# Routing of a mixture of experts: the last token block by row tile, inputs and rests scattered as two tensors

**Trace summary.** One profiled execution on the slowest core, in us unless ns is written; L12 is line 12 of the kernel. 1 busy time (PEld: TensorE's weight loads), 2 busy tenths in 40 slices (PEclk: granted clock), 3 DMA queues, 4 the chain that ended last, 5 costly groups with the idle time before them and its releaser, 6 DMA issues.

```text
span 774.7 us, 11612 instructions
## 1 busy us (share of the span) xinstructions
PE 645.9 (83%) x4427; PEld 614.7 (79%) x4427; DVE 485.1 (63%) x1018; ACT 328.2 (42%) x709; POOL 282.9 (37%) x335
## 2 busy tenths in 40 slices
PE   4999865999999958498998889999797724899994
PEld 3998844999999958487887778889797624899994
DVE  5677653657657487348969492955818450677773
ACT  4455432536353415456470605234042212767561
POOL 0115442637463671213407271240602061034444
PEclk9999986999999979799999999999997955999998
DMA  7354318900000000200000000000120038244731
GB/s 270 102 171 131 108 30 267 210 1 1 1 1 1 1 0 1 82 1 1 24 33 1 1 0 1 1 1 1 41 96 1 1 122 288 93 170 166 252 100 62
DMA packets 30661, 54.91 MB, mean 71 GB/s; under 512 B 5680, under 2 KB 22832, under 8 KB 29328
## 3 DMA queue, kind: packets, MB, share of 16 engines
q1 hardware_dynamic: 28224, 46.71, 19.3%
q0 software_dynamic: 2384, 7.49, 2.6%
HBM read 38.43 MB, written 15.77 MB: 70 GB/s over the span
## 4 chain that ended last, share of the span: by engine, by line
PE 58%; DVE 21%; issue 5%; POOL 5%; ACT 5%; DMA 3%; SPq 1%; ACTq 0%; POOLq 0%
PE ps L1362 12%; PE ps L1363 11%; PE ps L1364 11%; PE ps L1522 8%; PE ps L1556 7%; DVE t_rope L872 5%; PE ps L1506 3%; DVE s_att L888 2%; DVE work_a L751 1%; DVE soft_small L891 1%; DVE soft_small L896 1%; DVE xn_rows L802 1%; POOL wff_lo L566 1%; PE ps L1590 1%; DMA x_raw<-in_x 1%
## 5 line engine op out<-in xcount | busy, mean ns | idle before, releaser
L596 POOL TENSOR_TENSOR a_lo<-work_b,a_hi 128x384 fp32r<-128x384 f32 x64 | 70.8, 1113 | 74.7 <-ACT a_hi L1173 74.6
L1522 PE MATMUL ps<-s_att,v_spread 128*128 128x96 f32 x512 | 64.1, 289 | 12.9 <-issue 10.4
L1522 PEld LDWEIGHTS ps<-s_att,v_spread 128*128 128x128 f32 x512 | 63.1, 205 | 13.5 <-issue 13.5
L1362 PE MATMUL ps<-wtok_hi,xa_hi 128*128 128x256 f32 x192 | 59.6, 310 | 10.9 <-DVE xa_lo L708 8.6
L1180 ACT ACTIVATE work_b<-ps,vecs 128x384 f32<-128x384 f32 x64 | 37.2, 582 | 68.8 <-DVE work_b L825 27.9
L1506 PEld LDWEIGHTS ps<-q_att,k_spread 128*128 128x128 f32 x512 | 62.3, 192 | 1.3
L1506 PE MATMUL ps<-q_att,k_spread 128*128 128x96 f32 x512 | 61.5, 273 | 0.0
L831 DVE TENSOR_TENSOR work_b<-work_b 128x384 f32<-128x384 f32 x60 | 38.3, 639 | 31.9 <-ACT work_b L1180 31.9
L1362 PE MATMUL ps<-wff_hi,a_hi 128*128 128x256 f32 x192 | 54.4, 283 | 2.8 <-POOL a_lo L596 2.8
L1364 PE MATMUL ps<-wtok_hi,xa_lo 128*128 128x256 f32 x192 | 54.7, 285 | 0.0
L1363 PE MATMUL ps<-wtok_lo,xa_hi 128*128 128x256 f32 x192 | 54.6, 285 | 0.0
(11 more groups left out here) (244 smaller groups left out, 1896.8 us busy)
## 6 DMA issues: line engine op xcount, KB each, us to landing
xs<-zero_row SPq DMA_DIRECT2D x2, 3072.0 KB, 24.2
x_raw<-in_x SPq DMA_DIRECT2D x11, 512.0 KB, 3.8
w_even<-in_wexp SPq DMA_DIRECT2D x4, 1024.0 KB, 6.5
w_even<-in_wexp SPq DMA_DIRECT2D x8, 512.0 KB, 5.4
w_odd<-in_wexp SPq DMA_DIRECT2D x4, 1024.0 KB, 6.6
rest_rows<-xs SPq DMA_DIRECT2D x8, 387.0 KB, 3.5
xs_rows<-xs SPq DMA_DIRECT2D x8, 384.0 KB, 4.2
wtok_raw<-in_wtok SPq DMA_DIRECT2D x4, 512.0 KB, 5.8
```

Of the source, the lines that this page charges most:

```text
L596: nc.gpsimd.tensor_tensor(al[:, c % 4, :], accB[:, c % 4, :], ah[:, c % 4, :].bitcast(F32), ALU.subtract).then_inc(FB["lo_ready"], 1)
L1362: mm(dst, w[0], x[0], start=first, stop=False, skip_group_check=mixed)
L1522: ins = mm(ps[:, 4 + 2 * n + hp, b * 96:(b + 1) * 96], vC[:, 4 * q + b, hp * P:(hp + 1) * P], src, start=True, stop=True)
```

**Old kernel.**

- time, median of 3: 776.76 us (776.35 to 777.83)
- the profiled execution: 776.54 us, its span 774.7 us
- granted TensorE clock, mean of the span: 0.932
- PE, PEld: 645.9 us (83%), 614.7 us (79%)
- DVE, ACT, POOL: 485.1 us (63%), 328.2 us (42%), 282.9 us (37%)
- PE busy and clock, 602 to 616 us: 13.22 of 14.00 us, 1.00
- PE busy and clock, 616 to 626 us: 4.25 of 10.00 us, 0.64
- PE busy and clock, 626 to 634 us: 1.28 of 8.00 us, 0.50
- PE busy and clock, 634 to 647 us: 0.00 of 13.00 us, 0.50
- PE busy and clock, 660 to 700 us: 36.82 of 40.00 us, 0.96

**Reference program.**

```python
h = x + _attention(_rmsnorm(x, g1), wq, wk, wv, wo)
out = h + _moe(_rmsnorm(h, g2), router_w, router_b, w1, w2, w3)
...
def _moe(x, router_w, router_b, w1, w2, w3):
    xf = x.reshape(n, d)
    logits = xf @ router_w + router_b
    vals, idx = jax.lax.top_k(logits, TOPK)              # 2 of 8
    scores = jax.nn.softmax(vals, axis=-1)
    cap = int(np.floor(n * CAP_FRAC))                    # n / 8
    oh = jax.nn.one_hot(idx, E, dtype=jnp.float32)
    pos = jnp.cumsum(jnp.cumsum(oh, axis=0), axis=1).astype(jnp.int32)
    emask = oh * (pos < cap)
    tmask = jnp.sum(emask, axis=-1)
    assign = jnp.einsum('tke,e->tk', emask, jnp.arange(E, dtype=jnp.float32)).astype(jnp.int32)
    m = jnp.max(assign, axis=-1)                         # one expert for each token
    ff = lambda w1e, w2e, w3e: jax.nn.gelu(xf @ w2e * (xf @ w1e), approximate=False) @ w3e
    y = jax.vmap(ff)(w1, w2, w3)[m, jnp.arange(n)]
    slot = jnp.where(tmask[..., None] > 0, y[:, None, :], xf[:, None, :])
    return jnp.einsum('tkD,tk->tD', slot, scores)
```

**Patch.**

- The last block is handed over by row tile: output matmuls, residual, squares, `rstd`, input, turn, copy and logits each go by tile with semaphores of their own, the turn of the first tile among the output matmuls of the third.
- `xs` holds inputs only (256 values a row); id, weight and rest go to a second tensor `xs_rest` (258 a row). The inputs' scatters wait for the places alone; 12 scatters of rests follow behind them on GpSimd, once the rests are ready. The rests of experts 0 and 1 are loaded after that, with SyncE's copy of all rests to the output now issued ahead of them.
- On VectorE the places of the first part, and the low parts of expert 0's weights, come ahead of most of the last block's work; on ScalarE the high parts come ahead of its squares. The rests (`keep`) of the first part are spread between the tiles.

```diff
-        xs_d = nc.dram_tensor("xs", [NSLOT + TOK, ROW], F32).ap()
+        xs_d = nc.dram_tensor("xs", [NSLOT + TOK, DIM], F32).ap()
+        rest_d = nc.dram_tensor("xs_rest", [NSLOT + TOK, ROW - DIM], F32).ap()
...
             sp.wait_ge(empty_ready, 1)
-            slots = xs_d[0:NSLOT, :].rearrange("(r p) f -> p r f", p=P)
-            sp.dma_start(slots[:, :, 0:ID], bc(zrow[:, 0:ID], 1, NSLOT // P)).then_inc(empty_out, 16)
-            sp.dma_start(slots[:, :, REST:ROW], bc(zrow[:, REST:ROW], 1, NSLOT // P)).then_inc(empty_out, 16)
-            sp.dma_start(slots[:, :, ID:REST], empties[:]).then_inc(empty_out, 16)
+            slots, rests = (d[0:NSLOT, :].rearrange("(r p) f -> p r f", p=P) for d in (xs_d, rest_d))
+            sp.dma_start(slots, bc(zrow[:, 0:DIM], 1, NSLOT // P)).then_inc(empty_out, 16)
+            sp.dma_start(rests[:, :, REST - DIM:], bc(zrow[:, REST:ROW], 1, NSLOT // P)).then_inc(empty_out, 16)
+            sp.dma_start(rests[:, :, 0:REST - DIM], empties[:]).then_inc(empty_out, 16)
...
             sp.wait_ge(MO["scattered"], 16 * NTILE)
             for q in range(2):
                 load_slots(q, q)
+            sp.wait_ge(MO["rest_ready"], 1)
+            sp.dma_start(out[0:TOK, :].rearrange("(t p) f -> p t f", p=P), res).then_inc(rest_out, 16)
...
+            sp.wait_ge(MO["rest_scattered"], 16 * NTILE)
             for q in range(2):
                 load_rest(q, q)
-
-            sp.wait_ge(MO["rest_ready"], 2)
-            sp.dma_start(out[0:TOK, :].rearrange("(t p) f -> p t f", p=P), res).then_inc(rest_out, 16)
...
-            rstd_moe(NBLK - 1)
-            for part, (first, last) in enumerate(PARTS):
-                pool.wait_ge(MO["rest_ready"], part + 1)
-
-                pool.wait_ge(MO["slot_ready"], part + 1)
+
+            def rstd_tile(t):
+                pool.wait_ge(MO["sq_tile"], t + 1)
+                ch.link(nc.gpsimd.tensor_tensor(ssM[:, t:t + 1], ssM[:, t:t + 1], const[:, C_EPS2:C_EPS2 + 1], ALU.add))
+                nc.gpsimd.tensor_tensor(r3M[:, t:t + 1], ssM[:, t:t + 1], const[:, C_HALF:C_HALF + 1], ALU.pow).then_inc(MO["rstd_tile"], 1)
+
+            def scatter(first, last):
                 for t in range(first, last):
-                    pool.indirect_dma_start(xs_d, bass.IndirectOffsetOnAxis(ap=slotS[:, t:t + 1], axis=0), rows[:, t, :], None).then_inc(MO["scattered"], 16)
+                    pool.indirect_dma_start(xs_d, bass.IndirectOffsetOnAxis(ap=slotS[:, t:t + 1], axis=0), rows[:, t, 0:DIM],
+                                            None).then_inc(MO["scattered"], 16)
+
+            rstd_tile(0)
+            pool.wait_ge(MO["xf_ready"], NBLK - 1)
+            pool.wait_ge(MO["slot_ready"], 1)
+            scatter(0, 2)
+            rstd_tile(1)
+            scatter(2, 3)
+            rstd_tile(2)
+            scatter(3, PARTS[0][1])
+            pool.wait_ge(MO["xf_tile"], 3)
+            pool.wait_ge(MO["slot_ready"], 2)
+            scatter(*PARTS[1])
+            pool.wait_ge(MO["rest_ready"], 1)
+            for t in range(NTILE):
+                pool.indirect_dma_start(rest_d, bass.IndirectOffsetOnAxis(ap=slotS[:, t:t + 1], axis=0), rows[:, t, DIM:ROW],
+                                        None).then_inc(MO["rest_scattered"], 16)
             pool.wait_ge(rest_out, 16)
...
-                    pick(0)
-                    cap(0)
-                    weights(0)
-                    keep(0)
+                    return
                 dve.wait_ge(AT["o_ps"], i + 1)
...
-            def keep(part):
-
-                first, last = PARTS[part]
-                dve.wait_ge(MO["wx_ready"], part + 1)
-                dve.wait_ge(MO["xf_ready"], last // 3)
-                dve.wait_ge(MO["r_ready"], last // 3)
+            def keep(first, last):
+
                 for t in range(first, last):
                     ins = v.scalar_tensor_tensor(res[:, t, :], xf[:, t, :], wx[:, 0, t:t + 1], res[:, t, :], ALU.mult, ALU.add)
-                ins.then_inc(MO["rest_ready"], 1)
+                return ins
+
+            FIRST = NTILE - 3
+
+            def residual_tile(t):
+                dve.wait_ge(MO["o_tile"], t + 1)
+                v.tensor_tensor(xnR[:, FIRST + t, :], xnR[:, FIRST + t, :], ps[:, t, 0:DIM], ALU.add).then_inc(MO["h_tile"], 1)
+
+            def input_tile(t):
+                dve.wait_ge(MO["rstd_tile"], t + 1)
+                v.scalar_tensor_tensor(xf[:, FIRST + t, :], xnR[:, FIRST + t, :], r3M[:, t:t + 1], grow[:], ALU.mult,
+                                       ALU.mult).then_inc(MO["xf_tile"], 1)
+
+            def split_up(e, q):
+                dve.wait_ge(MO["up_hi_ready"], e + 1)
+                v.tensor_tensor(w_parts[q][1][:, 0:UP], w_up[q], w_parts[q][0][:, 0:UP].bitcast(F32), ALU.subtract).then_inc(MO["up_lo_ready"], 1)
 
             attention()
+            pick(0)
+            cap(0)
+            weights(0)
             place(0)
-            moe_input(3)
-            moe_rest(3)
-            moe_logits(3)
+            residual_tile(0)
+            split_up(0, 0)
+            residual_tile(1)
+            input_tile(0)
+            dve.wait_ge(MO["down_hi_ready"], 1)
+            v.tensor_tensor(w_parts[0][1][:, UP:], w_down, w_parts[0][0][:, UP:].bitcast(F32), ALU.subtract).then_inc(MO["down_lo_ready"], 1)
+            input_tile(1)
+            dve.wait_ge(MO["wx_ready"], 1)
+            dve.wait_ge(MO["xf_ready"], NBLK - 1)
+            dve.wait_ge(MO["r_ready"], NBLK - 1)
+            keep(0, 2)
+            residual_tile(2)
+            keep(2, 6)
+            input_tile(2)
+            dve.wait_ge(MO["h_tile"], 3)
+            v.tensor_tensor(res[:, moved(3), :], hR[:, moved(3), :], xnR[:, moved(3), :], ALU.add).then_inc(MO["r_ready"], 1)
+            keep(6, FIRST)
+            dve.wait_ge(MO["lg_tile"], 3)
+            v.tensor_tensor(logit[:, moved(3), :], ps[:, 7, 0:24].rearrange("p (t e) -> p t e", e=8), bc(rbias[:], 1, 3),
+                            ALU.add).then_inc(MO["lg_ready"], 1)
             pick(1)
             cap(1)
             place(1)
             weights(1)
-            keep(1)
-            def split_up(e, q):
-                dve.wait_ge(MO["up_hi_ready"], e + 1)
-                v.tensor_tensor(w_parts[q][1][:, 0:UP], w_up[q], w_parts[q][0][:, 0:UP].bitcast(F32), ALU.subtract).then_inc(MO["up_lo_ready"], 1)
+            dve.wait_ge(MO["wx_ready"], 2)
+            dve.wait_ge(MO["xf_tile"], 3)
+            dve.wait_ge(MO["r_ready"], NBLK)
+            keep(FIRST, NTILE).then_inc(MO["rest_ready"], 1)
 
             def x_low(e):
...
-            split_up(0, 0)
-            dve.wait_ge(MO["down_hi_ready"], 1)
-            v.tensor_tensor(w_parts[0][1][:, UP:], w_down, w_parts[0][0][:, UP:].bitcast(F32), ALU.subtract).then_inc(MO["down_lo_ready"], 1)
             x_low(0)
...
+            def square_tile(t):
+                act.wait_ge(MO["h_tile"], t + 1)
+                a_.activation(x2R[:, t, :], xnR[:, NTILE - 3 + t, :], ACT.Square, scale=1.0 / 16,
+                              accum_out=ssM[:, t:t + 1]).then_inc(MO["sq_tile"], 1)
+
+            def turned_tile(t):
+                act.wait_ge(MO["turn_tile"], t + 1)
+                a_.activation(xfT[:, :, t * P:(t + 1) * P], ps[:, 4 + t, 0:DIM].rearrange("p (c t) -> p c t", c=KC),
+                              ACT.Copy).then_inc(MO["turned_tile"], 1)
+
             attention()
-            moe_square(3)
             split_up(0, 0, 0)
             split_down(0, 0)
-            moe_turned(3)
+            act.wait_ge(MO["rstd_ready"], NBLK - 1)
+            square_tile(0)
+            square_tile(1)
+            act.wait_ge(MO["lg_ps"], NBLK - 1)
+            turned_tile(0)
+            square_tile(2)
+            turned_tile(1)
+            turned_tile(2)
             exp_route(1)
 
             def x_high(e):
...
+                if not nxt:
+                    last_output()
+                    return
...
+            def last_output():
+
+                for t in range(3):
+                    if t == 1:
+                        pe.wait_ge(MO["lg_ready"], NBLK - 1)
+                    for m in range(8):
+                        if t == 2 and m == 4:
+                            turn_tile(0)
+                        ins = mm(ps[:, t, 0:DIM], yC[:, m // 4, m % 4, t * P:(t + 1) * P], w2o[:, m, :], start=m == 0, stop=m == 7)
+                    ins.then_inc(MO["o_tile"], 1)
+                    if t == 0:
+                        count_kept(0)
+                logit_tile(0)
+                turn_tile(1)
+                logit_tile(1)
+                turn_tile(2)
+                logit_tile(2)
+                count_picks(1)
+                count_kept(1)
+
+            def turn_tile(t):
+                pe.wait_ge(MO["xf_tile"], t + 1)
+                for c in range(KC):
+                    ins = tr(ps[:, 4 + t, c * P:(c + 1) * P], xf[:, NTILE - 3 + t, c * P:(c + 1) * P], ident)
```

(20 more changed lines are left out.)

**Estimate beforehand.** No single engine binds: one dependent chain runs from the last attention output to the first expert. Savings of 3.6 + 2.7 + 2.9 = 9.2 us, less 1.2 for contention, give 776.8 - 8.0 = 768.8 us, range 766.0 to 773.0.

**Effect.** Change in run time: -0.82%.

The changed kernel took 771.03 us (median of 4 runs, 770.07 to 771.99) against 777.3 us (4 runs, 776.35 to 778.65): ratio 0.9918, 95% interval 0.9896 to 0.9940, 6.3 us less. The profiled executions were 776.54 us (span 774.7) and 771.67 us (span 769.9), at a mean granted clock of 0.932 and 0.931. The page's busy times hardly differ (PE 645.9 and 648.7 us, VectorE 485.1 and 484.5), but for GpSimd, 282.9 and 294.5 us: twelve scatters more.

The account below looks back on a forecast made before the run.

Parts of the forecast that it names:

- the two first terms: Last block to last scatters: logits by row tile 3.6 us sooner, and input scatters needing only places, 2.7 us saved.
- the loss: Taken off the savings for contention from 12 more GpSimd scatters and the output copy: 1.2 us.
- Tile by tile: Last output matmuls to logits at VectorE: steps by row tile instead of whole block, about 3.6 us saved.
- Scatters that wait for places only: Input scatters of the last three tiles: no longer waiting for weights and rests after the places, 2.7 us saved.
- The splits out of the scatters' way: First of the last three scatters takes 3.89 us beside VectorE's weight splits, a later one 0.96; 2.9 us saved.
- Contention: 12 more scatters, 15 us of GpSimd, and the output copy queued ahead of the rests: 1.2 us taken off.
- The way to slower: Expert 2's weights wait behind all rest scatters; were each stretched to 3.9 us, about 785 us; slower 0.06.

**Why the prediction was right.**

The forecast was 768.8 us, 8.0 us less, in a range of 766.0 to 773.0; measured were 771.03, 6.3 us less, ratio 0.9918. Direction and mechanism held, the size was 1.7 us too large, and one term of the sum stood on a step that was wrong.

**The main cause.** Between the last attention output and the first expert one dependent chain runs through all engines, and the change shortened it by 7.1 us, by handing the last block over tile by tile, by scattering inputs without waiting for weights and rests, and by moving weight splits away from those scatters: from the first output matmul of the last block (all offsets below are counted from it) to TensorE's turn, the transpose, of expert 0's inputs it was 42.31 us before and is 35.18 after. The experts behind it take the same time (122.5 and 122.2 us), and the end of the program takes 1.0 us more. 7.1 + 0.3 - 1.0 = 6.4 us, against 6.3 by the medians.

Within the 7.1 us the two traces give, forecast in brackets: 2.9 us to the logits (3.6), 2.0 between the places and the last scatters (2.7), 2.9 off these scatters themselves (2.9), 0.1 on the way from logits to places (0), and 0.7 lost from the last scatter's end to the turn (1.2). So the two first terms were 0.7 us too large each, the loss 0.5 too large, and the 1.0 us at the end of the program was left out: misses on both sides, which partly cancel.

**Tile by tile.** Said to bring the logits 3.6 us earlier; they came 2.9 us earlier (21.08 to 18.21). With everything else as changed but the block handed over whole they were at 21.08 (and the kernel took 774.39 us against 777.55), so it was the tiles. The shortfall lies where VectorE reaches the last residual: 2.1 us after the last matmul (617.65 to 619.77), where 1.5 were estimated, and then 4.8 us to the logits instead of 4.5. VectorE stood in wait for a rstd that GpSimd had queued behind two scatters: `2.02 <-POOL small L660` in the changed kernel's timeline. With the rstd put ahead of the scatters the logits came 1.2 us earlier (offset 17.05).

**Scatters that wait for places only.** Said to bring 2.7 us. The last three scatters start 0.78 us after the places where they started 2.74 us after them: 2.0 us. The forecast had let them start at once; the mechanism was right, the step from one engine to the next was left out. With this part alone the kernel took 775.04 against 777.55 us.

**The splits out of the scatters' way.** Said to bring 2.9 us, since the first of the last scatters took 3.89 us beside a split on VectorE and a later one 0.96. That the split was the cause is shown: with the splits moved and nothing else, it took 0.96 us, and the kernel 774.72 against 777.55. The Trainium skill, page "SBUF — State Buffer", section "SBUF: two separate sides", tells of a port pair that VectorE and GpSimd share as an exclusive lock, which a VectorE operation with two SBUF inputs contends for against a GpSimd operation that reads SBUF, and whichever starts first keeps it while the other waits. The traces agree for GpSimd in three cases: a scatter that began 0.4 us ahead of the split took its usual 0.96 us, one that began inside it ended 0.84 us after the split's end, and an operation of GpSimd on one value a partition took 1.57 us during a split and 0.19 without one. For VectorE they don't: the split that began while that first scatter still ran took 2.28 us, as long as with GpSimd idle.

This is the step that failed: the term was added as if its 2.9 us were free. Between the two traces the last scatters do show the 2.9 us. But the splits weren't taken out of the chain, but moved from one part of it to another, into the hand-over of the tiles, where GpSimd's rstd is wanted. With two tensors and tiles in place and VectorE's splits left where they were, the kernel took 770.0 us (ratio 0.9910, interval 0.9888 to 0.9932), no slower than the full change, and its turn came at 34.45 us instead of 35.18. On top of the other two parts the moved splits are worth nothing: 1.3 us saved at the scatters, 1.8 us lost in the tiles. With the inputs' scatters free to start early, only the third of them met the late split. Six kernels show how the parts depend on each other:

| turn of expert 0, us from the first output matmul | block whole | by tiles |
|---|---|---|
| one tensor, splits late (before) | 42.31 | |
| one tensor, splits early | 39.57 | |
| two tensors, splits late | 39.33 | 34.45 |
| two tensors, splits early | 37.72 | 35.18 (changed) |

Three steps in this table change one part only: the early splits are worth 2.7 alone and -0.7 beside two tensors and tiles, and the tiles are worth 2.5 with early splits. The two other steps away from 39.33, 4.9 by tiles and 1.6 by early splits, also carry the earlier places, the spread rests and, in the first, ScalarE's early high parts, so they are no clean price. Each turn is read from one trace.

**Contention.** 1.2 us were taken off, for the output copy and the rests' scatters. The slot loads did take longer from issue to turn (3.69 to 4.99 us, 1.3 more), while they were issued 0.6 us sooner after the last scatter's end (2.0 to 1.5 us). Of the two named causes the copy is out: with it held back the loads still took 4.85 us. The rests' scatters are the likely one, since slot loads issued after their end took no longer than in the kernel before (3.7 to 5.0 us to landing against 4.0 to 5.2); no run shows it by taking them away.

**The way to slower** did not come: the fear was that the 12 scatters of the rests, drawn out by VectorE, would hold back expert 2's weights. They took 0.96 us each and ended at 650.3 us (forecast near 650), the weight load was issued at 653.57, and ScalarE split those weights at 663.90, 5.7 us earlier than the 669.58 of before. The 785 us put on this case don't follow from its own terms: weights at 686 us where they are wanted near 661 are 25 us late, and 785 is only 16 above the forecast. No run tests it.

**Not in the sum at all:** the 1.0 us at the end of the program.

**What to carry to other kernels.**

Moving an operation out of one waiting stretch isn't free if it lands in another that waits too: before a saved stall is added to a sum, look at who runs beside the operation at its new place, and test each part of a change on top of the others as well as alone. Where VectorE works on two SBUF inputs for microseconds, keep GpSimd's short critical steps (an rstd, a scatter's start) ahead of it, and where one engine serves both a critical step and a queue of bulk work, put the critical step first. Compare traces from a common event close ahead of the change: here that event lay up to 5 us apart between profiles, nearly as much as the change saved, and between the two main ones the clock alone moved it by 1.6.

**What the runs showed that was not expected.**

- The end of the program grew by a fixed amount with the second tensor. From the end of the last store's issue to the end of the span it was 5.1 us before and 5.2 us with the splits moved alone; in all six profiled kernels with two tensors, the changed one among them, it was 6.1 to 6.2 us. The number of added semaphores doesn't grade it: one more (two tensors alone) gives the same 6.1 as nine more (6.2). No run tells whether it is the tensor, the first added semaphore or the twelve further scatters.
- Of two splits on VectorE with no room between them, a scatter waits now for one, now for both. One that began 0.89 us into the first (two tensors, splits late) ended 0.84 us after the first one's end, with the second under way. In the kernel before it began 0.36 us into the first and was held through both: it ended at 638.84 us, 0.83 us after the second one's end. In the kernel with the block handed over whole one began at 621.33 us beside six operations of 0.41 us each, also with two SBUF inputs, and ended at 623.38, 0.84 us after the last of them, taking 2.05 us; in the changed kernel one beside the last of three such operations (632.89) took 0.96. What decides between them stays open.
- The first output matmul of the last block, ahead of all that the change touches, lay up to 5 us apart between profiles (603.5 to 608.6 us). Between the two main profiles it is the granted clock: the same 64 matmuls took 9.13 and 10.68 us. For the others it isn't worked out; 4.4 of the 5 us were there already at the logits of the first block (518.88 to 523.25 us).
